# Reordering scale clamps, one rounding stage and two transposes in a fused attention and feed-forward kernel

## The edit

The clamps (step 1) of the two pieces of the down weights go from ahead of the second `o_step` to behind it. `front` is split: the peak of tile 3's first chunk stays ahead of tile 2's `back`, its clamp, reciprocal and scaling go behind it. The transposes of tile 2's input go ahead of the last block of tile 0's down product, and those of tile 3's first chunk ahead of the last block of tile 2's. The residual that opens the last product's bank goes from ahead of tile 2's transposes to behind them. ScalarE's order is changed to match, with the magnitudes of tile 3's first chunk still ahead of the copy of tile 1's output.

```diff
@@ -57,14 +57,14 @@
         return FINE if again or t == 0 else WIDE
 
     TAIL = [(("gu", 1, 0), (4, 5)), (("op", 2), (AHEAD[2],)), (("op", 3), (AHEAD[3],)), (("gu", 1, 1), (0, 1)),
-            (("th", 0, 0), (7,)), (("th", 0, 1), (6,)), (("th", 0, 2), (7,)), (("dn", 0), (6,)), (("tq", 2), (2,)), (("gu", 2, 0), (4, 5)),
+            (("th", 0, 0), (7,)), (("th", 0, 1), (6,)), (("th", 0, 2), (7,)), (("tq", 2), (2,)), (("dn", 0), (6,)), (("gu", 2, 0), (4, 5)),
             (("tq", 3), (3,)), (("gu", 2, 1), (0, 1)), (("gu", 3, 0), (2, 3)), (("th", 1, 0), (7,)), (("th", 1, 1), (6,)),
-            (("gu", 3, 1), (0, 1)), (("dn", 1), (4,)), (("th", 2, 0), (5,)), (("th", 2, 1), (7,)), (("dn", 2), (6,)),
-            (("th", 3, 0), (2,)), (("th", 3, 1), (3,)), (("dn", 3), (4,))]
+            (("gu", 3, 1), (0, 1)), (("dn", 1), (4,)), (("th", 2, 0), (5,)), (("th", 2, 1), (7,)), (("th", 3, 0), (2,)),
+            (("dn", 2), (6,)), (("th", 3, 1), (3,)), (("dn", 3), (4,))]
     BY_ACT = [("gu", 1, 0), ("less", 2), ("op", 2), ("less", 3), ("op", 3), ("gu", 1, 1), ("th", 0, 0), ("th", 0, 1), ("th", 0, 2),
-              ("absx", 2), ("absx", 3), ("dn", 0), ("tq", 2), ("gu", 2, 0), ("tq", 3), ("abs", 1, 0, 2), ("gu", 2, 1),
+              ("absx", 2), ("absx", 3), ("tq", 2), ("dn", 0), ("gu", 2, 0), ("tq", 3), ("abs", 1, 0, 2), ("gu", 2, 1),
               ("gu", 3, 0), ("th", 1, 0), ("th", 1, 1), ("abs", 2, 0, 2), ("gu", 3, 1), ("abs", 3, 0, 1), ("dn", 1), ("th", 2, 0), ("th", 2, 1),
-              ("abs", 3, 1, 2), ("dn", 2), ("th", 3, 0), ("th", 3, 1), ("dn", 3)]
+              ("abs", 3, 1, 2), ("th", 3, 0), ("dn", 2), ("th", 3, 1), ("dn", 3)]
     BY_POOL = [(0, 0), (0, 1), (0, 2), (1, 0), (1, 1), (2, 0), (2, 1)]
     BY_DVE = [(3, 0), (3, 1)]
     ADDED = [0, 1, 2]
@@ -720,10 +720,16 @@
                 bs = slice((D + lo) // BLK, (D + hi) // BLK)
                 return hid[:, t, lo:hi], qsc[:, t, bs], qrs[:, t, bs], fm[:, t % 2, lo:hi]
 
-            def front(t, first, end):
+            def peak(t, first, end):
                 v, sc, rs, m = of_chunks(t, first, end)
                 f_freed(dve, FI[(0, "gu", t, end - 1)])
-                for k in range(3):
+                link(round_stage(0, v, sc, rs, m, (1.0 / 6.0, UNTIE)))
+
+            def front(t, first, end, peaked=False):
+                v, sc, rs, m = of_chunks(t, first, end)
+                if not peaked:
+                    peak(t, first, end)
+                for k in range(1, 3):
                     link(round_stage(k, v, sc, rs, m, (1.0 / 6.0, UNTIE)))
                 ins = round_stage(3, v, sc, rs, m, (1.0 / 6.0, UNTIE))
                 if (t, first, end) in ABS:
@@ -867,9 +873,9 @@
             weight((2, 3), 5, 7)
             shifts(3, 1, (0, 1), bankM)
             weight((2, 3), 7, 8)
-            weight((4, 5), 0, 2)
+            weight((4, 5), 0, 1)
             o_step(1)
-            weight((4, 5), 2, 3)
+            weight((4, 5), 1, 3)
             project(0)
             project(1)
             weight((2, 3), 8, 9)
@@ -901,8 +907,9 @@
             hidden(2, 1)
             front(2, 0, 2)
             hidden(3, 0)
-            front(3, 0, 1)
+            peak(3, 0, 1)
             back(2, 0, 2)
+            front(3, 0, 1, True)
             hidden(3, 1)
             front(3, 1, 2)
             back(3, 0, 1)
@@ -1186,10 +1193,23 @@
                     op_ahead(3)
                 if t < SETS:
                     side(t, 1)
-            for st, _ in TAIL[:-2]:
-                if st == ("th", 2, 0):
-                    residual(LAST)
-                f_step((0,) + st)
+            for st, _ in TAIL[:-4]:
+                if st == ("tq", 2):
+                    turned = blocks_in((0, "th", 0, 2))
+                    for ch in range(2):
+                        down((0, "dn", 0), (0, "th", 0, ch), blocks_in((0, "th", 0, ch)))
+                    down((0, "dn", 0), (0, "th", 0, 2), turned[:-1])
+                    f_step((0, "tq", 2))
+                elif st == ("dn", 0):
+                    down((0, "dn", 0), (0, "th", 0, 2), turned[-1:]).then_inc(f_filled, 1)
+                else:
+                    f_step((0,) + st)
+            residual(LAST)
+            rest = blocks_in((0, "th", 2, 1))
+            down((0, "dn", 2), (0, "th", 2, 0), blocks_in((0, "th", 2, 0)))
+            down((0, "dn", 2), (0, "th", 2, 1), rest[:-1])
+            f_step((0, "th", 3, 0))
+            down((0, "dn", 2), (0, "th", 2, 1), rest[-1:]).then_inc(f_filled, 1)
             first = blocks_in((0, "th", 3, 0))
             down(LAST, (0, "th", 3, 0), first[:1])
             f_step((0, "th", 3, 1))
```

## The program it belongs to

```python
def fp4_quant_dequant(x):                      # BLOCK = 16, along the last dim
    xb = x.reshape(shape[:-1] + (shape[-1] // BLOCK, BLOCK))
    scale = jnp.max(jnp.abs(xb), axis=-1, keepdims=True) / 6.0
    scale = jnp.maximum(scale, jnp.float32(1e-12))
    xn = xb / scale
    idx = jnp.searchsorted(_MID, jnp.abs(xn))
    q = _GRID[idx] * jnp.sign(xn) * scale
...
def _L0_ffn_ref(x, w_gate, w_up, w_down):
    gate = fp4_linear(x, w_gate)               # both operands through fp4_quant_dequant
    y = fp4_linear(x, w_up)
    h = jax.nn.silu(gate) * y
    return fp4_linear(h, w_down)
...
x = x + _L0_xattn_ref(_layernorm(x), ctx_1024, ctx_1024, mask, ...)   # 16 heads of 16, D = 256
x = x + _L0_ffn_ref(_layernorm(x), w_gate, w_up, w_down)              # inner width 704
```

## The kernel as it stood

| what | value |
|---|---|
| time, median of 3 | 149.54 us (149.48 to 149.66) |
| the profiled execution, its own time | 149.49 us |
| its span on the slowest core | 147.0 us (cores 145.6 to 147.0) |
| TensorE / VectorE / ScalarE / GpSimd busy | 93% / 71% / 64% / 18% |
| granted TensorE clock, both dies | 0.999 and 1.000 |
| TensorE's share of the chain that ended last | 77% |
| TensorE idle ahead of tile 2's gate product, at 121.13 us | 0.61 us, for ScalarE's copy of the transposes |
| last ScalarE copy of the output, at 143.50 us | 0.37 us |

### One profiled run, no edit

One profiled execution on the slowest core, in us unless ns is written; L12 is line 12 of the kernel. 1 busy time (PEld: TensorE's weight loads), 2 busy tenths in 40 slices (PEclk: granted clock), 3 DMA queues, 4 the chain that ended last, 5 costly groups with the idle time before them and its releaser, 6 DMA issues.

```text
span 147.0 us, 2737 instructions; the slowest of 8 cores (145.6 to 147.0 us)
## 1 busy us (share of the span) xinstructions
PE 136.2 (93%) x1051; PEld 71.3 (48%) x1051; DVE 104.2 (71%) x235; ACT 93.9 (64%) x123; POOL 26.6 (18%) x44
## 2 busy tenths in 40 slices
PE   6778999999999999997999999999999989998880
PEld 2365755444343533342433335355356666676760
DVE  1135478684687887997499989998624998899900
ACT  4131338999998858996589995859691643352321
POOL 4002002000049200071030000910110311404030
PEclk9999999999999999999999999999999999999999
DMA  3899999100000000000000000000000001000021
GB/s 109 173 304 312 348 333 322 74 2 0 4 0 0 7 0 0 4 0 0 0 4 0 0 0 4 0 2 4 0 0 0 0 4 36 0 0 0 0 76 45
DMA packets 3040, 7.97 MB, mean 54 GB/s; under 512 B 336, under 2 KB 1360, under 8 KB 2768
## 3 DMA queue, kind: packets, MB, share of 16 engines
q1 hardware_dynamic: 3024, 7.77, 17.2%
HBM read 7.24 MB, written 0.52 MB: 53 GB/s over the span
## 4 chain that ended last, share of the span: by engine, by line
PE 77%; DVE 9%; DMA 6%; ACT 2%; SPq 2%; issue 1%; DVEq 0%
PE score L917 41%; PE o_ps L917 22%; PE bankM L917 11%; DMA cT<-ctx_rest 6%; SPq L227 2%; DVE wsc L485 1%; DVE wguT L529 1%; DVE wgu_raw L497 1%; DVE wgu_raw L499 1%; ACT xn L387 1%; ACT hqT L399 1%; DVE pq L582 1%; PE bankM L928 1%; DVE wsc L487 1%; PE bankM L1037 1%
## 5 line engine op out<-in xcount | busy, mean ns | idle before, releaser
L439 ACT ACTIVATE prob<-score,bsh 128x1024 f32<-128x1024 f32 x64 | 67.4, 1113 | 12.4 <-PE score L917 9.8
L917 PE MATMUL score<-qz,kT 32*128 32x512 f32 x256 | 40.0, 639 | 0.0
L917 PE MATMUL o_ps<-prob,v_aug 128*17 128x256 f32 x512 | 33.9, 382 | 0.7 <-DVEq L627 0.7
L917 PEld LDWEIGHTS o_ps<-prob,v_aug 128*17 128x17 f32 x512 | 11.9, 97 | 28.4 <-ACT prob L439 10.2
L917 PEld LDWEIGHTS score<-qz,kT 32*128 32x128 f32 x256 | 13.3, 183 | 11.2 <-issue 9.1
L917 PE MATMUL score<-wguT,xqT 128*128 128x384 f32 (+1 forms) x48 | 15.1, 461 | 0.6 <-ACT xqT L389 0.6
L299 POOL TENSOR_TENSOR wgu_raw<-wgu_raw,wsc 128x704 f32<-128x704 f32 x4 | 6.6, 1664 | 32.6 <-DVE wgu_raw L499 32.6
L917 PEld LDWEIGHTS score<-wguT,xqT 128*128 128x128 f32 x48 | 8.9, 190 | 4.9 <-issue 0.8
L328 POOL TENSOR_TENSOR hid<-hid,qsc 128x256 f32<-128x256 f32 (+3 forms) x7 | 5.2, 749 | 20.9 <-DVE hid L499 10.6
L362 ACT ACTIVATE ksq<-kT 128x256 bf16<-128x256 f32 (+1 forms) x5 | 2.3, 459 | 10.3 <-DVE kT L557 10.3
L292 POOL TENSOR_SCALAR rstd<-mv 128x2 f32<-128x2 f32 x4 | 1.0, 258 | 35.3 <-DVE mv L545 19.9
(11 more groups left out here) (168 smaller groups left out, 201.1 us busy)
## 6 DMA issues: line engine op xcount, KB each, us to landing
mask_in<-mask SPq DMA_DIRECT2D x2, 1024.0 KB, 13.4
wgu_raw<-w_gate_up SPq DMA_DIRECT2D x2, 704.0 KB, 13.4
wd_raw<-w_down SPq DMA_DIRECT2D x1, 768.0 KB, 17.6
cT<-ctx SPq DMA_DIRECT2D x2, 256.0 KB, 4.8
xres<-x SPq DMA_DIRECT2D x2, 256.0 KB, 7.8
cT<-ctx_rest SPq DMA_DIRECT2D x1, 512.0 KB, 8.3
out<-xn SPq DMA_DIRECT2D x4, 128.0 KB, 2.2
wvT<-w_v SPq DMA_DIRECT2D x1, 256.0 KB, 6.5
```

What stands on the lines that cost most here:

```text
L439: nc.scalar.activation(prob[:, t % NPROB, 2 * p:2 * p + 2, :], score[:, u:u + 2, :], ACT.Exp, scale=SCALE, bias=bsh[:, hf, m, p:p + 1]).th ...
L917: return nc.tensor.matmul(out, lhsT, rhs, start=start, stop=stop)
```

## On the chip

The kernel now needs 1.3% less time.

The changed kernel took 147.57 and 147.97 us, against 149.48 to 149.66 us before: ratio 0.9874, 95% interval 0.984 to 0.9909, so 1.9 us less (1.4 to 2.4). The medians over all runs would mix in executions in which one die was disturbed, so only ratios of undisturbed runs are given here. The profiled execution has a span of 145.5 us on the slowest core (all: 144.0 to 145.5), 1.5 us less than before; the granted clock is 0.996 to 1.000 on every core, so the clock has no part in it.

A forecast was written before the change was run, and what follows sets the result against it. The prediction took TensorE to bound the kernel where the change acts, standing twice behind VectorE; 0.8 (clamps) + 0.5 (tail) + 0.1 (tile 2's input) = 1.4 us off 149.54 gave 148.1 us, range 147.3 to 148.9.

The forecast's parts named there:

- the clamps: Middle: without two clamps before VectorE empties the bank, TensorE's 0.72 us wait goes, up to 0.15 us more; 0.8 us carried.
- Tile 2's input: Turning tile 2's input one block earlier gives about 0.1 us of the 0.61 us idle there.
- The tail: Tile 2's rounding starts 1.0 us earlier, tile 3's transposes leave the down product's shadow; 0.5 us kept of 1.1.
- 1.1 us at best: Tail's most possible gain, from tile 2's earlier down product and tile 3's transposes out from behind it.
- The hold: Tail: tile 3's delayed clamp falls into GpSimd's scaling of tile 2, at a cost of 0.3 to 1.2 us.
- the down product's start: Tail: tile 2's down product, at 136.45 us, can move up by as much as its rounding, 1.0 us.
- the way to a slower kernel: Tile 3's clamp and scaling wait for GpSimd, ScalarE holds back tile 1's copy, middle gain lost: 149.9 us; slower 0.03.

## Afterwards

### Why the prediction was right, and where it was not

I forecast 148.1 us (147.3 to 148.9); the kernel took 147.6 to 148.0 us. The sum was 0.8 + 0.1 + 0.5 = 1.4 us; the traces give 1.00 + 0.09 + 0.44 = 1.53 us.

**The main cause is the clamps.** I had said that TensorE's wait of 0.72 us ahead of a product with the values would go if VectorE emptied the bank ahead of the two clamps of the down weights. It did: with the clamps moved alone the kernel's time fell to 0.9922 of before, TensorE's wait went, and everything behind it ran 1.00 us earlier, to the last copy. That nothing of it would be lost on the way also held: from tile 2's first product to the last copy both kernels took 22.37 us.

**Its size was put too small.** I allowed up to 0.15 us on top of the wait of 0.72 us, and carried 0.8 us. TensorE had a second wait, 0.31 us ahead of the projection, for the output step that follows the emptying of the bank. That went as well, because the output step moved by 1.03 us and the product ahead of the projection by only 0.78 us. The term was 0.8 us and measured 1.00.

**Why the clamps cost that much.** I had noted that the clamps end with GpSimd's scaling, at 66.55 us. Of their 1.09 us the first took 0.99, until 66.59 us, and the second 0.18. Two runs show that it was held. In both the kernel before was left as it was but for a wait on GpSimd. With its scaling held back until the bank was empty, the clamps took 0.29 us where they stood and TensorE's wait of 0.72 us was gone; but the scaling then ran beside the output step's multiplication, which took 1.37 instead of 0.42 us, and the kernel was no faster (0.9994 of before, 0.997 to 1.0018). With the scaling held back until the whole output step was done, the clamps took 0.29 us again, the multiplication 0.43 us, and by the trace 0.78 of the 1.00 us went; the kernel took 0.9915 of before (0.9882 to 0.9947). The clamps were not long; one of them was held by GpSimd.

**Tile 2's input.** Turning it one block of tile 0's down product earlier was forecast to give 0.1 us and gave 0.09: TensorE waited 0.22 us for VectorE's rounded input ahead of the transposes, so one block less ahead of them gained little.

**The tail: right size, but a step on the way to it failed.** The tail is the stretch from tile 2's first gate product to the last copy. I had said that tile 2, rounded 1.0 us earlier, would let its down product start as much earlier; that this, with tile 3's transposes out from behind the product, was worth 1.1 us at best; and that 0.5 us would be left after tile 3's clamp was held by GpSimd. The tail went from 22.37 to 21.93 us, 0.44 less. The hold came as I said: the clamp took 0.82 instead of 0.18 us, and the scaling behind it 0.70 instead of 0.56 us. With the clamp alone put back ahead of tile 2's rounding the tail took 21.46 us by the trace: 0.91 us less than before, so that is what 1.1 us at best came to, and the held clamp cost 0.47 us of it. The timed ratio of that run, 0.9878 (0.9832 to 0.9924), does not resolve this.

The step that failed is the down product's start. It moved by 0.16 us (15.32 to 15.16 us behind the gate product) and not by up to 1.0; even with the clamp put back and not held it moved by 0.51 us, since GpSimd's two scalings, which the transposes wait for, then took 2.03 instead of 1.71 us. I had said that tile 2's transposes would no longer wait for the copy of tile 1's output. They don't, but the residual now stands between them and the down product, and it needs the bank that this copy frees: TensorE waits there for 0.62 us, 0.46 before, because ScalarE does the late magnitudes of tile 3 first. That is the path that I had named as the way to a slower kernel; it was taken, and cost less than what the rest gained. With tile 3's clamp, reciprocal and scaling all put back ahead of tile 2's rounding the tail took 21.83 us, 0.10 less than with them behind it. So the earlier rounding of tile 2, on which I had built the tail's term, brought nothing as it was made, and the 0.44 us came from the other edits. That the tail's 0.5 us was met is in part luck.

Of the 0.54 us that these gave in that last run, 0.03 lie ahead of the down product's start, where the move of the residual would act. The other 0.51 us lie behind it: TensorE turns tile 3's first chunk ahead of the last block of tile 2's down product, ScalarE's copy runs beside that block, and TensorE's wait for the copy fell from 0.66 to 0.23 us. No run made one of these edits without the other.

### What to carry to other kernels

Before moving an instruction, ask whether its duration is its own: compare it with the same operation elsewhere in the trace, and look at what GpSimd does at that moment. Here two clamps of 48 elements a row held up TensorE by a whole microsecond. Moving one instruction out of GpSimd's way can put another one into it, as the output step's multiplication, which went from 0.42 to 1.37 us, and tile 3's clamp in the tail both show. And judge each part of a change by the distance between two marks in the trace: of the parts of the tail's change that were made together, the reordering on TensorE took 0.5 us off and the split of tile 3's rounding put 0.1 us back on.

### What the runs showed of the hardware

- VectorE and GpSimd hold each other up, but not in all operations. Held, each time until about the end of an instruction of GpSimd (the first clamp of the kernel before ended at 66.59 us, GpSimd's scaling at 66.55): `tensor_scalar` in float32 (0.82 us for 24 elements a row instead of 0.18, 0.47 us for 20 instead of 0.18), `tensor_tensor` with both inputs in SBUF (1.37 us instead of 0.42), `scalar_tensor_tensor` (0.87 us instead of 0.56). Not held: a peak of 320 elements (0.48 us under tile 2's scaling in the kernel before, 0.49 us with GpSimd idle in the changed one), a `tensor_tensor` with one of its two inputs in PSUM (0.48 us under that scaling, 0.47 us with GpSimd idle), and the transposition of the bank under the weights' scaling (0.69 us, and 0.71 us with GpSimd idle). By the Trainium skill, page "SBUF — State Buffer", section "Who interferes with whom", a VectorE instruction in a mode that uses both ports, which `tensor_scalar` can enter, or one with two inputs in SBUF beside a GpSimd instruction that reads SBUF, contends with GpSimd for a port pair that they share; whoever is first holds it for its whole instruction; and `tensor_reduce`, the peaks here, never contends on trn2. The traces agree: `tensor_scalar` and the instructions with two inputs in SBUF were held, the peaks were not.
- The hold goes both ways, and VectorE gets its turn between two instructions of GpSimd. In the changed kernel the held clamp ended at 132.70 us, in the middle of the two scalings (131.64 to 133.35 us), not at their end. Where VectorE's scaling of 384 elements came between the same two, GpSimd's pair took 2.03 instead of 1.71 us, and TensorE's next transposes waited 0.49 us for it.
